# Cross-attention and expert layer: output projection in six fp32r products, its bias on Pool, and the output products in three groups of a step

## Chip, cores, metric

The kernel runs on one core of one Trainium2 chip. The metric is the device time of one execution in microseconds (us). A core has five engines with queues of their own: TensorE (PE; its weight loads are PEld), VectorE (DVE), ScalarE (ACT), GpSimd (POOL) and SyncE (SP, which issues most transfers).

## What is computed

```python
x = x + xattn(layernorm(x), ctx)      # x: 8 x 512 x 256, ctx: 8 x 64 x 128
x = x + ffn(layernorm(x))

def xattn(x, c):                      # 16 heads of 16 channels
    y = softmax(causal(q(x) @ k(x).T * scale)) @ v(x)
    y = y + softmax(qc(x) @ kc(c).T * scale) @ vc(c)
    return y @ Wp + bp                # the output projection, 256 x 256

def ffn(x):                           # 64 experts, top 3, capacity 128
    logits = x @ gate_w + gate_b      # top 3 by token, softmax of the three
    ...                               # first 128 tokens of each expert, gelu(x @ w1 + b1) @ w2 + b2, weighted sum
```

## The kernel before

There are three stages in one launch. `project` makes q, k and v in parts; `attend` does both attentions, the output projection, the second layer norm and the routing; `experts` runs the 64 experts. The stages overlap at their seams only.

`attend` goes in steps. A unit is one batch entry and four heads: 8 x 4 = 32 units, and a step `a` works on several units at once, `a.back(k)` being the unit k steps earlier. All engines' instruction order is written out by hand in a function `step` for each engine, and engines meet at counting semaphores. In one step the units are:

- `a`: scores by query, for the row maxima only (`scores_by_query`, line 856 and around on TensorE; `maxima`, lines 1117 and 1130 on VectorE).
- `m = a.back(1)`: the maxima are split into three bf16 parts on Pool (`split_maxima`), transposed (`maxima_to_rows`, line 879), copied (`copy_maxima`) and sent as extra rows of q by a transfer.
- `b = a.back(2)`: scores by key with the maxima inside (`scores_by_key`, lines 894 and 901), exponentials on ScalarE (line 1048) into `pt`, the causal masks on Pool (`mask`, four blocks j), and the output products of the blocks j = 0 and 1 (`outputs(b, 0)`, `outputs(b, 1)`, line 913).
- `o = a.back(3)`: the output products of the blocks j = 2 and 3, `cross_outputs` (line 922), the transposes to tokens (`outputs_by_token`, line 931), and the division on VectorE (`denominators`, `divide`, lines 1144 and 1148).
- `r[0] = a.back(7)`: a tile of 128 tokens, not a unit: y transposed (`y_by_channel`, line 941), copied by ScalarE (`copy_y`, line 1061), `projection` (lines 952 and 954), `residual` on VectorE (line 1159), the statistics of the norm (line 1246).
- `r[1]`: norm, transpose (line 964), gate logits (lines 972 and 974), the top values and their indices, `compare`.
- `r[2]`: `choose` with the running count `sofar` (line 1185), `places` (lines 980 and 981), `pick`, `place_rows` (to line 1212), and three indirect transfers of Pool into the slot table (`scatter`, line 803).

Each step has 13 slots, `for k in range(13)`. In every slot TensorE issues one group of scores by query and one by key, and then what is hung on that slot: in slot 0 `outputs(o, 2)`, in 1 `outputs(o, 3)`, `y_by_channel` and `places`, in 2 `cross_outputs`, in 3 `maxima_to_rows`, in 5 `projection`, in 6 `outputs_by_token`, in 7 `normal_by_channel`, in 9 `gate_logits` and `outputs(b, 0)`, in 11 `outputs(b, 1)`. VectorE takes one group of maxima in each slot, with its other work in between; ScalarE takes one group of exponentials in each.

The scores have two PSUM banks for each kind. A group waits for the reader of the group two before, `wait(pe, a_max, g - 1)` for the maxima (VectorE) and `wait(pe, b_exp, g - 1)` for the exponentials (ScalarE), g counting the groups from 0. All transposes of `m`, `r[0]` and `r[1]` share one bank (`T_BANK`), and projection, logits and places share another (`R_BANK`). The output products are column-tiled: four heads, each with 32 columns of weights, write four strips of 32 partitions:

```python
for h in range(G):
    mm = pe.matmul(ps[h * HD:(h + 1) * HD, O_BANK, j * P:S], vs[:, a.u, j].rearrange("p o d g -> p (o d g)")[:, h::G],
                   block(j)[:, h, :], start=(j == 0), stop=(j == NT - 1))
```

Pool's order in a step is: `negate`, `split_maxima`, `deviation`, `mask(b, 0)`, `scatter`, `mask(b, 1)`, `add_outputs`, `mask(b, 2)`, `mask(b, 3)`.

Of the kernel before, what the change touches and what calls it, by code (L numbers as in the profile page):

```python
# [5 lines left out]
ALU = mybir.AluOpType  # L6
# [8 lines left out]
P = 128  # L15
# [9 lines left out]
FC = F // P  # L25
BP, GB, ROWS = E, E + 1, E + 2
EPS = 1e-5
# [71 lines left out]
def layer_kernel(nc, x, ctx, Wk, bk, Wq, bq, Wv, bv, Wck, bck, Wcq, bcq, Wcv, bcv, Wp, bp,  # L99
# [12 lines left out]
    with ExitStack() as whole:  # L112
# [13 lines left out]
        with ExitStack() as first:  # L126
            def sb(name, shape, dt):
# [8 lines left out]
            gw_sb = sb("gw_sb", [P, KC, E], F32)  # L136
            bp_sb = sb("bp_sb", [PARTS, C], BF16)
            gb_sb = sb("gb_sb", [PARTS, E], BF16)
            route_weights = [(wp_sb, Wp.rearrange("(c p) n -> p c n", p=P)), (gw_sb, gate_w.rearrange("(c p) n -> p c n", p=P)),
                             (bp_sb, bias_d[:, BP]), (gb_sb, bias_d[:, GB, 0:E])]  # L140
            qk_in = [first.enter_context(nc.semaphore(f"a_qk_in{r}")) for r in range(U)]
# [53 lines left out]
def project(nc, blk, ps, ident, identb, x, ctx, Wk, bk, Wq, bq, Wv, bv, Wck, bck, Wcq, bcq, Wcv, bcv, bp, gate_b, b2, bias_d,  # L195
# [10 lines left out]
    with ExitStack() as st:  # L206
# [115 lines left out]
        def _(pool):  # L322
# [29 lines left out]
            for b in range(B):  # L352
                for n in range(NCH):
# [3 lines left out]
                    if b == 1 and n == 2:  # L357
                        pool.wait_ge(biases_in, 48)
                        pool.tensor_copy(biases_parts[:, 0], biases[:])
                        pool.drain()  # L360
                        pool.tensor_tensor(biases_rest[:], biases[:], biases_parts[:, 0], ALU.subtract)
                        pool.drain()
                        pool.tensor_copy(biases_parts[:, 1], biases_rest[:])
                        pool.drain()
                        pool.tensor_tensor(biases_parts[:, 2], biases_rest[:], biases_parts[:, 1], ALU.subtract).then_inc(biases_ready, 1)
                        pool.wait_ge(biases_ready, 1)
                        pool.dma_start(bias_d.rearrange("i e c -> e i c"), biases_parts[:]).then_inc(init_out, 16)
# [84 lines left out]
        def _(act):  # L452
# [52 lines left out]
            act.wait_ge(biases_zero, 1)  # L505
            act.dma_start(biases[BP:BP + 1], bp.rearrange("(a c) -> a c", a=1)).then_inc(biases_in, 16)
            act.dma_start(biases[GB:GB + 1, 0:E], gate_b.rearrange("(a c) -> a c", a=1)).then_inc(biases_in, 16)
# [106 lines left out]
def attend(nc, blk, ps, ident, identb, qk, cks, vs, cvs, maskb, tri, loads, qk_in, v_in, c_in, route_in, parts_out, v_out,  # L614
# [15 lines left out]
    with ExitStack() as st:  # L630
# [15 lines left out]
        x_in_sb = sb("x_in_sb", [P, 2, C], F32)  # L646
        yT = sb("yT", [P, 2, KC, P], F32)
        x1 = sb("x1", [P, 3, C], F32)
# [32 lines left out]
        xn_out = [sem("xn_out0"), sem("xn_out1")]  # L681
        yT_psum, yT_ready, p_psum, x1_ready = (sem(n) for n in ("yT_psum", "yT_ready", "p_psum", "x1"))
        var_ready, rstd_ready, shift_ready, xn_ready, xnT_psum, xnT_ready = (
# [74 lines left out]
        def _(pool):  # L758
# [20 lines left out]
            def add_outputs(a):  # L779
# [6 lines left out]
                pool.tensor_tensor(y_all[:, a.b % 2, :, a.u * G * D:(a.u + 1) * G * D], parts[0], parts[1], ALU.add).then_inc(y_ready, 1)  # L786

            def deviation(r):
                pool.wait_ge(var_ready, r.s)

                wait(pool, xn_ready, r.s - 2)
                pool.tensor_tensor(rstd[:, r.u % 2:r.u % 2 + 1], base[:, r.u % 2:r.u % 2 + 1], power[:], ALU.pow).then_inc(rstd_ready, 1)
# [14 lines left out]
            def step(a):  # L807
                m, b, o = a.back(1), a.back(2), a.back(3)
                r = [a.back(LAG + k) for k in range(DEPTH)]
                if r[2].exists:  # L810
                    negate(r[2])
                if m.exists:
                    split_maxima(m)
                if r[1].exists:
                    deviation(r[1])
                if b.exists:
                    mask(b, 0)
                if r[2].exists:
                    scatter(r[2])
                if b.exists:  # L820
                    mask(b, 1)
                if o.exists:
                    add_outputs(o)
                if b.exists:
                    mask(b, 2)
                    mask(b, 3)
# [14 lines left out]
        def _(pe):  # L841
# [29 lines left out]
            def maxima_to_rows(a):  # L871
# [3 lines left out]
                if a.back(LAG - 1).exists:  # L875
                    pe.wait_ge(yT_ready, a.back(LAG - 1).s)
                if a.back(LAG + 1).exists:
# [56 lines left out]
            def y_by_channel(r, m):  # L934

                pe.wait_ge(y_ready, U * (r.b + 1))
                wait(pe, mT_ready, min(m.s - 1, TOTAL))
                wait(pe, yT_ready, r.s - 1)
                wait(pe, xnT_ready, r.s - 2)
                for c in range(KC):  # L940
                    mm = pe.transpose(ps[:, T_BANK, c * P:(c + 1) * P], y_all[:, r.b % 2, r.u, c * P:(c + 1) * P], ident[:])
                mm.then_inc(yT_psum, 1)

            def projection(r):
                pe.wait_ge(yT_ready, r.s)

                if r.s == 1:
                    pe.wait_ge(route_in, 16 * 4)
                    pe.wait_ge(consts, 1)
                wait(pe, x1_ready, r.s - 1)  # L950
                wait(pe, place_read, r.s - 2)
                pe.matmul(ps[:, R_BANK, 0:C], one[:], bp_sb[:], start=True, stop=False)
                for c in range(KC):
                    mm = pe.matmul(ps[:, R_BANK, 0:C], yT[:, r.u % 2, c, :], wp_sb[:, c, :], start=False, stop=(c == KC - 1))  # L954
                mm.then_inc(p_psum, 1)

            def normal_by_channel(r, m):
                pe.wait_ge(xn_ready, r.s)

                wait(pe, mT_ready, min(m.s, TOTAL))  # L960
                wait(pe, yT_ready, min(r.s + 1, TOTAL))
                wait(pe, xnT_ready, r.s - 1)
# [20 lines left out]
            def step(a):  # L983
                m, b, o = a.back(1), a.back(2), a.back(3)
                r = [a.back(LAG + k) for k in range(DEPTH)]
                for k in range(NA):
# [4 lines left out]
                    if k == 0 and o.exists:  # L991
                        outputs(o, 2)
                    if k == 1 and o.exists:
                        outputs(o, 3)
                    if k == 1 and a.s == TOTAL + 3:
# [3 lines left out]
                    if k == 1 and r[2].exists:  # L999
                        places(r[2])  # L1000
                    if k == 2 and o.exists:
                        cross_outputs(o)
                    if k == 3 and m.exists:
                        maxima_to_rows(m)
# [6 lines left out]
                    if k == 9 and r[1].exists:  # L1011
                        gate_logits(r[1])
                    if k == 9 and b.exists:
                        outputs(b, 0)
                    if k == 11 and b.exists:
                        outputs(b, 1)
# [12 lines left out]
        def _(act):  # L1029
# [27 lines left out]
            def copy_y(r):  # L1057
                act.wait_ge(yT_psum, r.s)

                wait(act, p_psum, r.s - 2)  # L1060
                act.copy(yT[:, r.u % 2].rearrange("p c n -> p (c n)"), ps[:, T_BANK, 0:C]).then_inc(yT_ready, 1)

# [21 lines left out]
            def step(a):  # L1084
                b, o = a.back(2), a.back(3)
                r = [a.back(LAG + k) for k in range(DEPTH)]
                for k in range(NB):
# [13 lines left out]
                    if k == 7 and r[1].exists:  # L1101
                        copy_normal(r[1])

            unrolled(TOTAL, EXTRA, step)

        @blk.vector
        def _(dve):
# [38 lines left out]
            def divide(a):  # L1146
# [3 lines left out]
                                  ).then_inc(oT_read, 1)  # L1150

            def residual(r):
                dve.wait_ge(p_psum, r.s)
                dve.wait_ge(x_in[r.u % 2], 16 * ((r.s - 1) // 2 + 1))

# [59 lines left out]
            def step(a):  # L1215
# [8 lines left out]
                for k in range(NA):  # L1224
# [8 lines left out]
                    if k == 3 and r[2].exists:  # L1233
                        dve.drain()
                        place_rows(r[2])
                    if k == 4 and m.exists:
                        copy_maxima(m)
                    if k == 6 and r[0].exists:
                        residual(r[0])
# [230 lines left out]
```

## Time and profile before

| | |
|---|---|
| median of 3 runs | 1137.4 us (1133.06 to 1138.84) |
| profiled execution | 1138.47 us, of which the span is 1136.7 us |
| TensorE busy | 1048.1 us, 92% |
| VectorE busy | 771.1 us, 68% |
| ScalarE busy | 729.4 us, 64% |
| GpSimd busy | 567.2 us, 50% |
| granted TensorE clock, mean | 0.961 of full |

The attention stage lies from about 160 to 660 us of the span, the experts from there to the end. Busy times of TensorE are from an instruction's start to the modelled end of its result, so neighbouring ones overlap. A timeline row merges equal instructions in sequence: its time is from the first one's start to the last one's end.

### The profile page before, as it was taken

The numbers are of one execution on the slowest core, as the hardware profiler recorded it, in microseconds if no ns is written. First come the engines' busy times: TensorE is split into PE (matmuls) and PEld (weight loads), VectorE is DVE, ScalarE is ACT, GpSimd is POOL, SyncE is SP. The second block draws the span as 40 slices with busy tenths as digits, with TensorE's granted clock in tenths as the row PEclk, the third lists the DMA queues.
The fourth block names the chain that finished last, engine by engine and source line by source line (L and its number), as shares of the span: only waits on it lengthen the run. The fifth ranks groups of instructions, "written<-read, shape, count | busy, mean of one in ns | idle before, by whom it ended". The sixth has DMA issues, their size and how long they took to land.

```text
span 1136.7 us, 25331 instructions
## 1 busy us (share of the span) xinstructions
PE 1048.1 (92%) x8340; PEld 784.0 (69%) x8340; DVE 771.1 (68%) x1796; ACT 729.4 (64%) x1500; POOL 567.2 (50%) x674
## 2 busy tenths in 40 slices
PE   4888888899999999999998649999999999999996
PEld 3677634445555555555554339999999999999996
DVE  4777486668888888888875426666666666666663
ACT  3677525656666666666665238777777777777773
POOL 2577523325555555555556544433455554655452
PEclk9999969999999999999999559999999999999998
DMA  5678987788889888988849108999999999999992
GB/s 175 186 246 232 284 182 95 103 111 118 133 116 132 122 132 121 132 124 129 123 119 292 56 26 275 335 332 329 331 348 334 336 331 337 334 334 333 332 335 45
DMA packets 212639, 241.30 MB, mean 212 GB/s; under 512 B 53006, under 2 KB 187613, under 8 KB 212547
## 3 DMA queue, kind: packets, MB, share of 16 engines
q1 hardware_dynamic: 195810, 222.05, 76.4%
q0 software_dynamic: 15552, 17.30, 8.0%
q8 instruction: 45, 0.74, 0.3%
q10 hardware_dynamic: 1188, 0.85, 0.3%
q14 instruction: 44, 0.36, 0.1%
HBM read 197.70 MB, written 41.68 MB: 211 GB/s over the span
## 4 chain that ended last, share of the span: by engine, by line
PE 79%; DVE 5%; SPq 4%; issue 3%; DMA 3%; ACT 3%; POOL 2%; DVEq 0%; POOLq 0%; ACTq 0%
PE ps L1354 20%; PE ps L913 7%; PE ps L856 7%; PE ps L1369 6%; PE ps L1371 5%; PE ps L1370 5%; PE ps L901 5%; PE ps L954 3%; PE ps L922 3%; PE ps L931 2%; PE ps L410 2%; DVE masked_scores L1117 2%; PE ps L894 2%; PE ps L974 2%; PE ps L867 1%
## 5 line engine op out<-in xcount | busy, mean ns | idle before, releaser
L1048 ACT ACTIVATE pt<-ps 128x512 f32<-128x512 f32 (+1 forms) x352 | 194.1, 567 | 155.9 <-PE ps L901 155.1
L1320 POOL DMA_INDIRECT out_rows<-yg,tab x64 | 147.1, 2299 | 219.5 <-DMA out_rows<-yg,tab 189.7
L1354 PE MATMUL ps<-xgT,w_sb 128*128 128x128 f32 x2048 | 241.4, 277 | 0.0
L1354 PEld LDWEIGHTS ps<-xgT,w_sb 128*128 128x128 f32 x2048 | 236.0, 194 | 0.0
L1429 DVE TENSOR_TENSOR w_lo<-w_sb,w_hi 128x2048 fp32r<-128x2048 f32 x64 | 146.7, 2293 | 60.2 <-ACT w_hi L1394 60.2
L1394 ACT CAST w_hi<-w_sb 128x2048 fp32r<-128x2048 f32 x64 | 121.5, 1898 | 88.1 <-PE ps L1371 88.0
L1117 DVE CUSTOM_DVE_ANT_0 masked_scores<-ps,tri 128x384 bf16<-128x384 f32 (+1 forms) x256 | 153.5, 619 | 36.0 <-PE ps L856 34.2
L1399 ACT ACTIVATE hT<-ps,b1T 128x128 f32<-128x128 f32 x512 | 146.0, 368 | 25.3 <-PE ps L1354 21.4
L1369 PE MATMUL ps<-w_hi,h_hi 128*128 128x256 f32 x512 | 151.4, 296 | 0.0
L856 PE MATMUL ps<-qk 96*128 96x384 bf16 (+3 forms) x512 | 143.9, 314 | 6.5 <-DVE negm L1130 2.5
L1371 PE MATMUL ps<-w_hi,h_lo 128*128 128x256 f32 x512 | 144.6, 282 | 0.0
L1370 PE MATMUL ps<-w_lo,h_hi 128*128 128x256 f32 x512 | 144.6, 282 | 0.0
L776 POOL TENSOR_SCALAR_AFFINE_SELECT pt<-pt 128x512 f32<-128x512 f32 x128 | 83.1, 650 | 121.8 <-ACT pt L1048 121.5
L901 PE MATMUL ps<-qk 99*128 99x256 bf16 (+3 forms) x512 | 129.1, 303 | 5.6 <-ACT pt L1048 4.2
L1130 DVE TENSOR_REDUCE negm<-ps 128x8 f32<-128x512 f32 (+2 forms) x160 | 109.9, 688 | 29.8 <-PE ps L867 19.3
L803 POOL DMA_INDIRECT slot_table<-row,slot x96 | 97.1, 1011 | 60.0 <-DVE slot L1212 40.3
L1433 DVE TENSOR_TENSOR h_lo<-hT,h_hi 128x512 fp32r<-128x512 f32 x128 | 88.2, 689 | 55.9 <-ACT h_hi L1404 55.9
L856 PEld LDWEIGHTS ps<-qk 96*128 96x128 bf16 x512 | 49.8, 99 | 108.2 <-DVE negm L1117 52.8
L1369 PEld LDWEIGHTS ps<-w_hi,h_hi 128*128 128x128 f32 x512 | 97.6, 191 | 7.7
L913 PE MATMUL ps<-pt,vs 128*32 128x512 f32 (+3 forms) x1024 | 99.0, 459 | 2.4 <-POOL pt L776 2.3
L1370 PEld LDWEIGHTS ps<-w_lo,h_hi 128*128 128x128 f32 x512 | 97.9, 191 | 0.0
L1371 PEld LDWEIGHTS ps<-w_hi,h_lo 128*128 128x128 f32 x512 | 97.8, 191 | 0.0
(156 smaller groups left out, 1796.2 us busy)
## 6 DMA issues: line engine op xcount, KB each, us to landing
w_sb<-in_L_ffn_w SPq DMA_DIRECT2D x128, 1024.0 KB, 7.7
qk_parts<-parts SPq DMA_DIRECT2D x96, 192.0 KB, 4.3
qk<-qk_parts SPq DMA_DIRECT2D x32, 576.0 KB
qk<-qk_parts SPq DMA_DIRECT2D x96, 128.0 KB
qk<-qk_parts SPq DMA_DIRECT2D x96, 64.0 KB
x_sb<-in_x SPq DMA_DIRECT2D x8, 512.0 KB, 5.1
v_rows<-va SPq DMA_DIRECT2D x8, 512.0 KB, 4.7
vs<-v_rows SPq DMA_DIRECT2D x32, 128.0 KB, 7.9
```

What stands on the lines that cost most here:

```text
L856: mm = pe.matmul(ps[:, bank, i * w:(i + 1) * w], qk[0:KQ, a.u, Q, h, t * P:(t + 1) * P], qk[0:KQ, a.u, K, h, 0:w], start=True, stop=(t > 1))
L901: mm = pe.matmul(ps[:, bank, i * WID[j]:(i + 1) * WID[j]], qk[0:KM, a.u, K, h, j * P:(j + 1) * P], qk[0:KM, a.u, Q, h, j * P:S], start=Tru ...
L913: mm = pe.matmul(ps[h * HD:(h + 1) * HD, O_BANK, j * P:S], vs[:, a.u, j].rearrange("p o d g -> p (o d g)")[:, h::G], block(j)[:, h, :], st ...
L1048: act.activation(dst, src, ACT.Exp).then_inc(b_exp, 1)
L1117: dve.tensor_tensor_reduce(out=masked_scores[:, k % 3, 0:w], in0=ps[:, bank, 0:w], in1=tri[:, S - w:S], scale=-1.0, scalar=-LOW, op0=ALU.a ...
L1320: pool.indirect_dma_start(out=out, out_offset=bass.IndirectOffsetOnAxis(ap=tab[:, a.s - 1, 0:1].bitcast(U32), axis=0), in_=yg[:, a.u], in_ ...
L1354: mm = pe.matmul(ps[:, 2 + 2 * (a.u % 2) + n // 4, (n % 4) * P:(n % 4 + 1) * P], w1_sb[:, a.u, c, n * P:(n + 1) * P], xgT[:, a.u % 2, c, : ...
L1369: pe.matmul(bank, h_hi[:, par, n, :], w2_hi[:, par, n, :], start=False, stop=False)
L1370: pe.matmul(bank, h_hi[:, par, n, :], w2_lo[:, par, n, :], start=False, stop=False)
L1371: mm = pe.matmul(bank, h_lo[:, par, n, :], w2_hi[:, par, n, :], start=False, stop=(n == FC - 1))
L1399: act.activation(hT[:, a.u % 2, n, :], ps[:, 2 + 2 * (a.u % 2) + n // 4, (n % 4) * P:(n % 4 + 1) * P], ACT.Gelu, bias=b1T[:, bass.ds((a.b ...
L1429: dve.tensor_tensor(w2_lo[:, par], w2_sb[:, a.u], w2_hi[:, par].bitcast(F32), ALU.subtract).then_inc(w2_split, 1)
```

## The change

- The output projection was a bias product with a row of ones, and two float32 products (recorded as four passes). It becomes six products of fp32r parts: y is split in `yT_hi` and `yT_lo`, the weights in `wp_hi` and `wp_lo`, and hi*hi, hi*lo and lo*hi are added for both halves of the channels. ScalarE's copy now writes `yT_hi`; VectorE makes `yT_lo` by a subtraction, `second_y`, in slot 2 after `pick`. What waited for the copy of y (the projection and the users of the transpose bank) now waits for the subtraction.
- The weights are split once, by ScalarE before its first step and by VectorE in step 4.
- The bias no longer goes through the bf16 parts. It is loaded to all 128 partitions, and Pool adds it to the residual input (`add_bias`), after `deviation` and ahead of `mask(b, 0)`. `residual` waits for that.
- TensorE's order: `outputs(o, 3)` goes from slot 1 to slot 2, directly ahead of `cross_outputs`; `outputs(b, 0)` from slot 9 and `outputs(b, 1)` from slot 11 both go to slot 12; `maxima_to_rows` goes from slot 3 to 4 and VectorE's `copy_maxima` from 4 to 5.

```diff
-            bp_sb = sb("bp_sb", [PARTS, C], BF16)
+            bp_sb = sb("bp_sb", [P, C], F32)
...
-                             (bp_sb, bias_d[:, BP]), (gb_sb, bias_d[:, GB, 0:E])]
+                             (bp_sb, bp.rearrange("(a c) -> a c", a=1).to_broadcast([P, C])), (gb_sb, bias_d[:, GB, 0:E])]
...
-            act.dma_start(biases[BP:BP + 1], bp.rearrange("(a c) -> a c", a=1)).then_inc(biases_in, 16)
...
-        yT = sb("yT", [P, 2, KC, P], F32)
+        yT_hi, yT_lo = sb("yT_hi", [P, 2, KC, P], F32R), sb("yT_lo", [P, 2, KC, P], F32R)
+        wp_hi, wp_lo = sb("wp_hi", [P, KC, C], F32R), sb("wp_lo", [P, KC, C], F32R)
...
+            def add_bias(r):
+
+                pool.wait_ge(x_in[r.u % 2], 16 * ((r.s - 1) // 2 + 1))
+                pool.tensor_tensor(x_in_sb[:, r.u % 2], x_in_sb[:, r.u % 2], bp_sb[:], ALU.add).then_inc(xb_ready, 1)
+
...
                     deviation(r[1])
+                if r[0].exists:
+                    add_bias(r[0])
                 if b.exists:
                     mask(b, 0)
...
                 if a.back(LAG - 1).exists:
-                    pe.wait_ge(yT_ready, a.back(LAG - 1).s)
+                    pe.wait_ge(yT_split, a.back(LAG - 1).s)
...
             def projection(r):
-                pe.wait_ge(yT_ready, r.s)
+                pe.wait_ge(yT_split, r.s)
...
-                pe.matmul(ps[:, R_BANK, 0:C], one[:], bp_sb[:], start=True, stop=False)
-                for c in range(KC):
-                    mm = pe.matmul(ps[:, R_BANK, 0:C], yT[:, r.u % 2, c, :], wp_sb[:, c, :], start=False, stop=(c == KC - 1))
+                u = r.u % 2
+                pairs = [(c, y, w) for c in range(KC) for y, w in ((yT_hi, wp_hi), (yT_hi, wp_lo), (yT_lo, wp_hi))]
+                for i, (c, y, w) in enumerate(pairs):
+                    mm = pe.matmul(ps[:, R_BANK, 0:C], y[:, u, c, :], w[:, c, :], start=(i == 0), stop=(i == len(pairs) - 1))
                 mm.then_inc(p_psum, 1)
...
                     if k == 0 and o.exists:
                         outputs(o, 2)
-                    if k == 1 and o.exists:
-                        outputs(o, 3)
...
                     if k == 2 and o.exists:
+                        outputs(o, 3)
                         cross_outputs(o)
-                    if k == 3 and m.exists:
+                    if k == 4 and m.exists:
                         maxima_to_rows(m)
...
-                    if k == 9 and b.exists:
+                    if k == 12 and b.exists:
                         outputs(b, 0)
-                    if k == 11 and b.exists:
                         outputs(b, 1)
...
-                act.copy(yT[:, r.u % 2].rearrange("p c n -> p (c n)"), ps[:, T_BANK, 0:C]).then_inc(yT_ready, 1)
+                act.copy(yT_hi[:, r.u % 2].rearrange("p c n -> p (c n)"), ps[:, T_BANK, 0:C]).then_inc(yT_first, 1)
...
+            def second_y(r):
+                dve.wait_ge(yT_first, r.s)
+                dve.tensor_tensor(yT_lo[:, r.u % 2].rearrange("p c n -> p (c n)"), ps[:, T_BANK, 0:C],
+                                  yT_hi[:, r.u % 2].rearrange("p c n -> p (c n)").bitcast(F32), ALU.subtract).then_inc(yT_split, 1)
...
             def residual(r):
                 dve.wait_ge(p_psum, r.s)
-                dve.wait_ge(x_in[r.u % 2], 16 * ((r.s - 1) // 2 + 1))
+                dve.wait_ge(xb_ready, r.s)
...
+                    if k == 2 and r[0].exists:
+                        second_y(r[0])
-                    if k == 4 and m.exists:
+                    if k == 5 and m.exists:
                         copy_maxima(m)
+                    if k == 12 and a.s == U:
+                        second_projection()
```

## Rows read from the trace of the kernel before

**Rows 1.** The page: busy time by engine, and the clock in 40 slices.
```profile
PE 1048.1 (92%) x8340; PEld 784.0 (69%) x8340; DVE 771.1 (68%) x1796; ACT 729.4 (64%) x1500; POOL 567.2 (50%) x674
...
PEclk9999969999999999999999559999999999999998
```

**Rows 2.** Stretch, us, then PE, PEld, DVE, ACT, POOL busy, clock, DMA, GB/s.
```profile
350.00:580.00 230.00, 229.11 (x2001) 123.86 (x2000) 196.83 (x640) 146.10 (x321) 127.93 (x224) 1.00 0.84 123
```

**Rows 3.** Timeline, TensorE, one step: start us, us, engine, line, what, count.
```profile
401.49 0.41 PE L867 MATMUL ps<-cks,qk 96*128 96x64 bf16 x8
...
402.17 0.23 PE L856 MATMUL ps<-qk 96*128 96x128 bf16 x1
...
402.64 0.38 PE L901 MATMUL ps<-qk 99*128 99x512 bf16 x1
402.95 0.67 PE L913 MATMUL ps<-pt,vs 128*32 128x256 f32 x8
...
406.58 0.34 PE L856 MATMUL ps<-qk 96*128 96x384 bf16 x1
...
408.10 0.28 PE L952 MATMUL ps<-bp_sb,one 3*128 3x256 bf16 x1
...
409.27 0.33 PE L856 MATMUL ps<-qk 96*128 96x384 bf16 x1
...
410.48 0.38 PE L856 MATMUL ps<-qk 96*128 96x512 bf16 x1
...
412.91 1.09 PE L913 MATMUL ps<-pt,vs 128*32 128x512 f32 x8
...
415.06 0.88 PE L913 MATMUL ps<-pt,vs 128*32 128x384 f32 x8
415.87 0.32 PE L867 MATMUL ps<-cks,qk 96*128 96x64 bf16 x5
```

**Rows 4.** Timeline, VectorE, same step; in brackets the idle time before.
```profile
403.33 0.69 DVE L1130 TENSOR_REDUCE negm<-ps 128x4 f32<-128x512 f32 x1
...
404.57 0.19 DVE L1185 TENSOR_TENSOR sofar<-sofar,chosen 128x64 bf16<-128x64 bf16 x1
...
406.96 0.56 DVE L1117 CUSTOM_DVE_ANT_0 masked_scores<-ps,tri 128x384 bf16<-128x384 f32 x1 [0.43 <-PE ps L856]
...
409.02 0.08 DVE L1117 DVE_READ_ACCUMULATOR2_ANT negm<- 128x1 f32 x1
...
410.12 0.42 DVE L1159 TENSOR_TENSOR x<-ps,x_in_sb 128x256 f32<-128x256 f32 x1
410.90 0.69 DVE L1117 CUSTOM_DVE_ANT_0 masked_scores<-ps,tri 128x512 bf16<-128x512 f32 x1 [0.36 <-PE ps L856]
...
414.99 0.08 DVE L1117 DVE_READ_ACCUMULATOR2_ANT negm<- 128x1 f32 x1
```

**Rows 5.** Timeline, TensorE, expert stage.
```profile
802.59 0.28 PE L1371 MATMUL ps<-w_hi,h_lo 128*128 128x256 f32 x1
802.71 0.28 PE L1369 MATMUL ps<-w_hi,h_hi 128*128 128x256 f32 x1
```

**Rows 6.** Timeline, ScalarE, same step as rows 3.
```profile
406.18 0.37 ACT L1061 COPY yT<-ps 128x256 f32<-128x256 f32 x1
```

**Rows 7.** Timeline, all engines, 599.7 to 600.7 us.
```profile
599.80 0.72 POOL L786 TENSOR_TENSOR y_all<-y 128x256 f32<-128x256 f32 x1
599.86 0.72 DVE L1185 TENSOR_TENSOR sofar<-sofar,chosen 128x64 bf16<-128x64 bf16 x1
```

**Rows 8.** Timeline, GpSimd, same step as rows 3.
```profile
402.99 0.24 POOL L797 TENSOR_SCALAR neg_top<-top 128x1 f32<-128x1 f32 x1 [1.38 <-DVE top_i L1169]
...
404.83 0.57 POOL L792 TENSOR_TENSOR r_rstd<-r_base,r_power 128x1 f32<-128x1 f32 x1
407.94 0.68 POOL L776 TENSOR_SCALAR_AFFINE_SELECT pt<-pt 128x512 f32<-128x512 f32 x1 [2.54 <-ACT pt L1048]
```

**Rows 9.** Timeline, TensorE, the tail of the attention stage.
```profile
630.11 2.08 PE L954 MATMUL ps<-wp_sb,yT 128*128 128x256 f32 x4
```

More of the change, by code:

```diff
@@ L25 @@
 FC = F // P
-BP, GB, ROWS = E, E + 1, E + 2
+GB, ROWS = E, E + 1
 EPS = 1e-5
@@ L357, in _ @@
                     if b == 1 and n == 2:
-                        pool.wait_ge(biases_in, 48)
+                        pool.wait_ge(biases_in, 32)
                         pool.tensor_copy(biases_parts[:, 0], biases[:])
@@ L681, in attend @@
         xn_out = [sem("xn_out0"), sem("xn_out1")]
-        yT_psum, yT_ready, p_psum, x1_ready = (sem(n) for n in ("yT_psum", "yT_ready", "p_psum", "x1"))
+        yT_psum, yT_first, yT_split, p_psum, x1_ready = (sem(n) for n in ("yT_psum", "yT_first", "yT_split", "p_psum", "x1"))
+        xb_ready, wp_first, wp_split = sem("xb"), sem("wp_first"), sem("wp_split")
         var_ready, rstd_ready, shift_ready, xn_ready, xnT_psum, xnT_ready = (
@@ L937, in y_by_channel @@
                 wait(pe, mT_ready, min(m.s - 1, TOTAL))
-                wait(pe, yT_ready, r.s - 1)
+                wait(pe, yT_split, r.s - 1)
                 wait(pe, xnT_ready, r.s - 2)
@@ L944, in projection @@
             def projection(r):
-                pe.wait_ge(yT_ready, r.s)
+                pe.wait_ge(yT_split, r.s)
                 if r.s == 1:
+                    pe.wait_ge(wp_split, 1)
                     pe.wait_ge(route_in, 16 * 4)
@@ L960, in normal_by_channel @@
                 wait(pe, mT_ready, min(m.s, TOTAL))
-                wait(pe, yT_ready, min(r.s + 1, TOTAL))
+                wait(pe, yT_split, min(r.s + 1, TOTAL))
                 wait(pe, xnT_ready, r.s - 1)
@@ L1102, in step @@
                         copy_normal(r[1])
+            act.wait_ge(route_in, 16 * 4)
+            act.copy(wp_hi[:], wp_sb[:]).then_inc(wp_first, 1)
             unrolled(TOTAL, EXTRA, step)
@@ L1150, in divide, with second_projection @@
                                   ).then_inc(oT_read, 1)
+            def second_y(r):
+                dve.wait_ge(yT_first, r.s)
+                dve.tensor_tensor(yT_lo[:, r.u % 2].rearrange("p c n -> p (c n)"), ps[:, T_BANK, 0:C],
+                                  yT_hi[:, r.u % 2].rearrange("p c n -> p (c n)").bitcast(F32), ALU.subtract).then_inc(yT_split, 1)
+            def second_projection():
+                dve.wait_ge(wp_first, 1)
+                dve.tensor_tensor(wp_lo[:], wp_sb[:], wp_hi[:].bitcast(F32), ALU.subtract).then_inc(wp_split, 1)
             def residual(r):
                 dve.wait_ge(p_psum, r.s)
-                dve.wait_ge(x_in[r.u % 2], 16 * ((r.s - 1) // 2 + 1))
+                dve.wait_ge(xb_ready, r.s)
                 if r.s > 3:
```

## The prediction

> **What bounds the kernel now.** The page comes first: TensorE is busy 92% of the span, and its clock is at the full level in nearly all slices, low only around the two seams [rows 1]. The change touches the middle stage alone, so the next view is the busy time of one stretch in it. From 350 to 580 us TensorE is busy 229.1 of 230 us, VectorE 196.8, the others less [rows 2]. "Busy" counts pipelined ends, so the share can't say how much of it is waiting. The timeline of one step does. A step repeats every 14.38 us (401.49 to 415.87 [rows 3]).
>
> In what follows t is 0 where slot 0's first product starts (402.17 [rows 3]), so slot 3 starts at t = 4.41, slot 6 at 7.10, slot 7 at 8.31. TensorE runs in program order, and a slot's scores for the maxima may start only when VectorE has finished the slot two before (two banks). So VectorE is the second candidate: where does it starve, and where is TensorE ahead of it? It stands idle 0.43 us before slot 3, after the cross outputs, and 0.36 us before slot 7, after the eight transposes [rows 4]. From slot 7 it works without a gap until its slot 10 is done: 410.90 to 415.07 = 4.17 us, because the softmax division (after slot 7) and the statistics and the top logit (after slot 9) stand between the maxima. In that time TensorE is not stalled for long: outputs(b, 0), 1.02 us, lies between slots 9 and 10, and outputs(b, 1), 0.81 us, between 11 and 12 [rows 3]. When VectorE ends slot 10 at 415.07, slot 12 follows at 415.87. The 0.80 us between is TensorE working. So in the order of before, TensorE's queue sets the period, and VectorE's longest burst is covered by the two output groups.
>
> **The change, part by part.** All times per step unless said.
>
> Projection. Now a bias product and four float32 passes take 408.10 to 409.27 = 1.17 us [rows 3]. The expert stage has the same form as the new products, 128x256 fp32r behind a 128-column load, at 0.12 us start to start (802.59 to 802.71 [rows 5]). Six make 0.72, and some 0.1 to fill: 0.82. TensorE saves 0.35 us.
>
> Second part of y. ScalarE's copy stays (0.37 us, ended at 406.55 [rows 6]). VectorE gains a subtraction that reads PSUM and SBUF, 128x256: the residual has that shape, 0.42 us [rows 4]. It comes after the pick of slot 2, in front of slot 3, where VectorE idles 0.43 us. It costs nothing as long as that gap is there, 0.42 if it is gone.
>
> Merged groups. The column-tiled groups last 0.67, 0.88 and 1.09 us for 256, 384 and 512 columns: 0.21 us for each 128 columns and 0.25 fixed, of which 0.07 overlaps the next instruction (the 384 one starts at 415.06, the next at 415.87) [rows 3]. So 0.18 us goes with each group. A full product of 512 columns before a group also takes 0.31 us to the group (402.64 to 402.95) where 0.21 would do, some 0.1 more. Putting outputs(o, 3) next to the cross outputs saves 0.14 + 0.09 = 0.23. Putting (b, 0) next to (b, 1) saves 0.17 and makes one run of 1.02 + 0.81 - 0.17 = 1.67 us. Together with the projection: 0.75 us less TensorE work.
>
> The Trainium skill, TensorEngine Tiling (Array Packing), section Tiling Modes, says that changing the tiling mode, and not just the tile, drains TensorE. The fixed 0.18 us agrees. By that rule alone, two tiled runs fewer make a step 0.4 us shorter; with the projection's 0.35 the sum would be 0.75 us less a step, which is rival B's time, where the chain below gives 0.59 more.
>
> What the move uncovers. Now no output group is between slots 9 and 12, and both stand behind slot 12, where VectorE has only slot 12 and the short end of step. Follow the new order from t = 0, each time taking the later of "the engine is free" and "its input is there":
> - TensorE reaches slot 3 at 4.41 - 0.23 = 4.18. VectorE starts it 0.38 later (406.58 to 406.96), at 4.56. The subtraction (input at about 3.9) is over by 4.4.
> - VectorE: slot 3, place_rows, slot 4, to the end of the accumulator read: 406.96 to 409.10 = 2.14, so 6.70.
> - TensorE is through the shorter projection at about 6.4 and waits for that. It starts slot 6 at 6.76 (a hand-over is taken as 0.06, at most the 0.17 from 409.10 to 409.27). So of the projection's 0.35 most is lost.
> - Slot 6, transposes and slot 7's scores to VectorE: 409.27 to 410.90 = 1.63, so 8.39.
> - VectorE's burst: 4.17, so 12.56. On the way TensorE, which is through the gate logits at 10.4, has to wait before its slot 10 for VectorE's slot 8 (10.7), before slot 11 for slot 9 and before slot 12 for slot 10. It starts slot 12 at 12.62.
> - Slot 12 takes 0.68 (401.49 to 402.17), the joined outputs 1.67: next t = 0 at 14.97.
>
> That is 0.59 us more than 14.38, although 0.75 us less is computed. The 1.83 us of outputs leave the place where they covered VectorE's burst, and come where VectorE starves.
>
> Pool's add. 128x256 with two SBUF inputs: 0.72 us, as Pool's other add of this form [rows 7]. It is queued behind the rstd of deviation() and in front of mask(b, 0) and the scatter; Pool has idle time there (rstd ends at 405.40, the next mask waits for exponentials), so nothing behind it is late. But where does it fall? Slot 12 on TensorE to Pool's negate is 1.50 us now, negate to the end of the rstd 2.41 [rows 3, 8]. In the new order the negate comes at 14.15 and the rstd ends at t = 1.6, so the add lies from 1.6 to 2.3. VectorE starts its slot 0 at 0.7, and `sofar` 1.24 later (403.33 to 404.57 [rows 4]), at 1.95, inside the add. Rows 7 show what such an encounter does: `sofar`, 0.19 us otherwise, took 0.72 beside Pool's add and ended 0.06 after it. Then hot_ready comes at 2.4 and places(), which TensorE would start at 2.2, is up to 0.28 late, and slots 2 and 3 with it. The price is 0 to 0.28 us a step; I take 0.20, since the overlap has 0.35 us of margin on one side only. The Trainium skill, SBUF — State Buffer, section SBUF: two separate sides, describes this as an exclusive lock between a GpSimd instruction and a VectorE one with two SBUF inputs. The trace agrees.
>
> Sum. A full step becomes 14.38 + 0.59 + 0.20 = 15.17 us. Twenty-three steps (10 to 32) have all parts: +18.2 us. Steps 4 to 9 have less VectorE work, but the division after slot 7 too; I take half of 0.59 for each, +1.8 (bounds -2.4 and +3.6). In the tail the projection runs at the low clock, and its float32 passes alone last 2.08 us [rows 9]; six products of half that streaming save some 0.9, and the subtraction in front gives 0.4 back, in six steps, and the last two attention steps have fewer drains. Pool's chain of scatters is nearly as long there, so I take -2 (bounds -5 and +1). Splitting the weights once, a wider bias load and one fewer small one lie beside the projection stage and the first steps: 0 (up to +0.5). Total +18. The profiled execution took 1138.5 us (span 1136.7 and 1.8 around it), 1.1 over the median of 1137.4. Forecast: 1137.4 + 18 = 1155 us.
>
> **Rivals.**
> A. Forecast, VectorE's burst uncovered. The size hangs on the two sums: with the add free of charge it is +14, with 0.3 us less in the chain +7; with 0.28 for the add and the full hand-over of 0.17 twice, +26. So 1144 to 1163. For it: each link is a row. Against: the order is worked out for a step that no trace shows.
> B. Faster: drains saved, burst covered. If the chain through VectorE were some 0.8 us shorter than I find (its slot 7 starting that much earlier, since TensorE has less to do before it), TensorE's queue would still set the period. Then each step loses 0.75 us, 23 x 0.75 = 17, and the others some 3 to 5: 1116. Half of it: 1127. It decides at a chain shorter than 14.38, that is, 0.79 us less than I add up. For it: TensorE's 229.1 of 230. Against: slot 7 can't start earlier than slot 4's end allows.
> C. It cancels: the saved work and the new waits are equal, 1132 to 1143. For it: the same as for B, a chain 0.6 to 1.0 us shorter than my sum, with other waits that eat what TensorE saves.
> D. Worse: Pool's masks or the row DMA come late for the joined outputs as well. One more wait of 0.5 us a step gives 1167. Against: masks 0 and 1 are done more than a microsecond before slot 12 ends.
>
> **Chances.** A 0.72, B 0.14, C 0.10, D 0.04. A measurement of this kernel tells 0.5% (5.7 us) from no change. Slower by more takes A and D but for the small end of A, 0.72; within, 0.12; faster, 0.16. The range must leave out no more than 2 in 10: 1130 cuts the deeper half of B, 1164 cuts D and A's far end. A's own range is 1144 to 1163.
>
> **What would show it.** Right: a step of about 15.2 us; TensorE idle before slots 10, 11 and 12 for VectorE's maxima, about 1.1 us in sum; VectorE idle about 1 us before slot 0; three column-tiled runs per step, the last about 1.7 us; projection about 0.8 us, followed by a wait before slot 6; `sofar` much longer than 0.19 us. Wrong: a step under 14.4 us with no waits at slots 10 to 12, or a VectorE burst from slot 7 to 10 clearly under 4.1 us.

## The result and the profile after

The changed kernel takes 1170.1 us (median of 4 runs, 1166.2 to 1178.9) against 1138.1 us for the kernel before (4 runs). The ratio is 1.029, with a 95% interval of 1.025 to 1.033: slower, as forecast, but by 32 us where 18 were forecast, and outside the range of 1130 to 1164. Here and below the times are medians of all executions of a kernel, while the ratios leave out executions that were slow as a whole (over 1.5% above the fastest of their kernel).

The page of the changed kernel, with the busy times and the clock, answers to [rows 1]; the stretch from 350 to 580 us to [rows 2].

```profile
PE 1047.9 (90%) x8372; PEld 788.0 (68%) x8372; DVE 789.8 (68%) x1829; ACT 731.2 (63%) x1501; POOL 589.8 (51%) x706
...
PEclk9999979999999999989999658999999999999999
```

```profile
core 0: us, PE busy (x) PEld busy (x) DVE busy (x) ACT busy (x) POOL busy (x), PEclk, DMA share, GB/s
350.00:580.00 230.00, 215.42 (x1855) 116.54 (x1847) 186.83 (x600) 135.25 (x297) 125.19 (x217) 0.95 0.77 116
```

TensorE's busy time in the whole kernel is the same to 0.2 us (1048.1 and 1047.9), although its work became less. In the middle of the attention stage it was busy 229.1 of 230 us and is now 215.4, and VectorE fell from 196.8 to 186.8. Neither of the two is busier: both wait more, for each other. (At a lower clock the same product counts as busy for longer; the joined run below shows it.) The other new thing stands in the clock row and in the column before the DMA share. Before, the clock was full in the whole stretch (1.00); now it is 0.95, and the slices between the two seams show an 8 and, less plainly, rounded nines.

One step of the changed kernel on TensorE, undisturbed by that (timeline; start, duration, what, idle time before it), which answers to [rows 3]:

```profile
426.27 1.74 PE L921 MATMUL ps<-pt,vs 128*32 128x512 f32 x16
427.95 0.23 PE L864 MATMUL ps<-qk 96*128 96x128 bf16 x1
...
432.29 0.34 PE L864 MATMUL ps<-qk 96*128 96x384 bf16 x1
...
433.63 0.36 PE L964 MATMUL ps<-wp_hi,yT_hi 128*128 128x256 f32 x1
...
434.31 0.28 PE L964 MATMUL ps<-wp_hi,yT_lo 128*128 128x256 f32 x1
434.87 0.34 PE L864 MATMUL ps<-qk 96*128 96x384 bf16 x1 [0.28 <-DVE negm L1127]
...
436.08 0.38 PE L864 MATMUL ps<-qk 96*128 96x512 bf16 x1
...
437.93 0.66 PE L984 MATMUL ps<-gw_sb,xnT 128*128 128x64 f32 x4
438.90 0.39 PE L864 MATMUL ps<-qk 96*128 96x512 bf16 x1 [0.31 <-DVE negm L1127]
...
440.58 0.41 PE L875 MATMUL ps<-cks,qk 96*128 96x64 bf16 x8 [0.33 <-DVE negm L1127]
```

The joined run of `outputs(b, 0)` and `(b, 1)` lasts 426.27 to 427.95 = 1.68 us (worked out beforehand: 1.67). Slot 3 starts 4.34 us after slot 0 (4.18). The six products take 433.63 to 434.43, 0.80 us in the row terms of the forecast (0.82), and behind them TensorE waits for VectorE before slot 6, then before slot 10 (the gate logits start at 437.93 and take 0.59 us to the next start where nothing waits, so they are through at 438.52; slot 10 starts at 438.90) and before slot 12. The brackets give 0.28, 0.31 and 0.33 us. Measured from start to start against the kernel before, the waits before slots 10, 11 and 12 are 0.38, 0.15 and 0.39 us, 0.92 in sum (forecast: about 1.1). From 426.27 to the same place one step later, 441.25, is 14.98 us.

VectorE in the same step, for [rows 4], and Pool, for [rows 8]:

```profile
428.62 0.69 DVE L1140 TENSOR_REDUCE negm<-ps 128x4 f32<-128x512 f32 x1 [1.09 <-PE ps L867]
...
429.86 0.41 DVE L1205 TENSOR_TENSOR sofar<-sofar,chosen 128x64 bf16<-128x64 bf16 x1
...
432.67 0.56 DVE L1127 CUSTOM_DVE_ANT_0 masked_scores<-ps,tri 128x384 bf16<-128x384 f32 x1 [0.19 <-PE ps L864]
...
436.50 0.69 DVE L1127 CUSTOM_DVE_ANT_0 masked_scores<-ps,tri 128x512 bf16<-128x512 f32 x1 [0.27 <-PE ps L864]
...
440.44 0.08 DVE L1127 DVE_READ_ACCUMULATOR2_ANT negm<- 128x1 f32 x1
```

```profile
428.94 0.58 POOL L798 TENSOR_TENSOR r_rstd<-r_base,r_power 128x1 f32<-128x1 f32 x1
429.50 0.71 POOL L792 TENSOR_TENSOR x_in_sb<-x_in_sb,bp_sb 128x256 f32<-128x256 f32 x1
```

The idle time of VectorE is where the forecast put it: 1.09 us before slot 0, behind the joined run. `sofar` takes 0.41 us for 0.19, and ends when Pool's add ends (430.27 and 430.21).

Now the clock. Granted clock in four stretches of 4 us (the column after the five engines), and TensorE's timeline there:

```profile
core 0: us, PE busy (x) PEld busy (x) DVE busy (x) ACT busy (x) POOL busy (x), PEclk, DMA share, GB/s
386.00:390.00 4.00, 3.67 (x25) 2.63 (x24) 3.41 (x14) 3.20 (x7) 1.75 (x2) 1.00 1.19 120
390.00:394.00 4.00, 3.49 (x30) 1.95 (x27) 3.88 (x13) 2.59 (x6) 3.55 (x5) 1.00 0.39 113
394.00:398.00 4.00, 3.87 (x26) 1.09 (x26) 2.05 (x9) 1.04 (x2) 2.50 (x8) 0.57 0.34 87
398.00:402.00 4.00, 4.00 (x51) 2.19 (x47) 3.05 (x9) 2.33 (x6) 0.83 (x2) 1.00 1.14 154
```

```profile
392.45 0.39 PE L864 MATMUL ps<-qk 96*128 96x512 bf16 x1 [0.31 <-DVE negm L1127]
...
394.13 0.51 PE L875 MATMUL ps<-cks,qk 96*128 96x64 bf16 x8 [0.33 <-DVE negm L1127]
...
395.13 2.96 PE L921 MATMUL ps<-pt,vs 128*32 128x512 f32 x16
398.02 0.23 PE L864 MATMUL ps<-qk 96*128 96x128 bf16 x1
```

In this step the clock is at its lower level, 1.2 GHz, for most of the time between 394 and 398 us. The joined run takes 395.13 to 398.02 = 2.89 us there and 1.68 us at 2.4 GHz. What TensorE did before the fall: the step's usual waits before slots 10 to 12, and no longer one. The falls between 170 and 620 us all have this place in the step: each fall comes between 1.1 us before and 0.4 us after the start of the joined run. Why it falls in some steps and holds in others with the same waits is not shown.

Taken from one step's transpose of the maxima to the next one's, the kernel before has steps of 14.38 us in the steady part and nowhere a half-clock stretch between 170 and 620 us. The changed one has 14.98 us in undisturbed steps and 16.2 to 16.7 us in ten others, with one more of 15.57 among the early steps of 13.95. A twelfth half-clock stretch, 612.7 to 616.1 us, lies in the last of these steps (14.92 us), which has no undisturbed neighbour and is not counted among the eleven.

That gives the sum. From the first to the last of these 32 transposes the profile before takes 437.3 us, the one after 466.5: 29.2 us more. Eleven disturbed steps cost 15.4 us over their undisturbed neighbours; the other 13.8 us are the longer step. Ahead of the first and behind the last the two differ by -2.2 and +0.7 us. The span grew by 27.7 us.

### The profile page after: what moved, and what is told of

Same layout as the page of the kernel before. It is cut to its first block, busy times and chain, and to the rows that moved or that the text cites. A ratio compares the mean times of both kernels' runs of the same rounds, so it can differ in the third digit from the quotient of the medians.

```text
span 1164.4 us, 25461 instructions
## 1 busy us (share of the span) xinstructions
PE 1047.9 (90%) x8372; PEld 788.0 (68%) x8372; DVE 789.8 (68%) x1829; ACT 731.2 (63%) x1501; POOL 589.8 (51%) x706
## 4 chain that ended last, share of the span: by engine, by line
PE 67%; DVE 16%; issue 5%; DMA 3%; POOL 3%; ACT 3%; SPq 1%; DVEq 1%; POOLq 0%; ACTq 0%
PE ps L1378 20%; DVE masked_scores L1127 9%; PE ps L921 8%; PE ps L1393 6%; PE ps L1395 5%; PE ps L1394 5%; PE ps L864 5%; PE ps L909 3%; PE ps L930 2%; PE ps L939 2%; PE ps L410 2%; DMA qk_parts<-parts 2%; PE ps L875 1%; PE ps L867 1%; PE ps L1367 1%
## 5 line engine op out<-in xcount | busy, mean ns | idle before, releaser
L921 PE MATMUL ps<-pt,vs 128*32 128x512 f32 (+3 forms) x1024 | 107.3, 520 | 0.0
```

## The experiments

Theory T: moving two outputs out of slots 9 and 11 uncovered VectorE's burst, which makes the step longer, and the waits that this gives TensorE let its clock fall. Its rivals: P, the added work of the projection's new form does it; C, the clock falls for another reason than the waits. None of the kernels leaves out a part of the computation. The ratio is to the kernel before on the same chip. The steps and the half-clock stretches in them are those of the profiled execution, between the first and the last of the 32 transposes; the last step, with one more such stretch in "changed" and in "order alone", is left out.

| kernel | us | ratio, 95% interval | undisturbed step, us | half-clock steps |
|---|---|---|---|---|
| before | 1137 to 1141 | | 14.38 | 0 |
| changed | 1170.1 | 1.029 (1.025 to 1.033) | 14.98 | 11 |
| order alone | 1169.9 | 1.027 (1.021 to 1.034) | 14.87 | 13 |
| projection alone | 1142.2 | 1.003 (1.000 to 1.007) | 14.49 | 0 |
| both (b) outputs back | 1144.3 | 1.007 (1.004 to 1.010) | 14.69 | 0 |
| changed, waits filled | 1153.7 | 1.013 (1.004 to 1.022) | 14.97 | 0 |
| (b) outputs back, add late | 1139.8 | 1.002 (1.000 to 1.004) | 14.47 | 0 |
| outputs(b, 0) back | 1130.0 | 0.993 (0.991 to 0.996) | 14.05 | 0 |
| the same, Pool moves | 1127.4 | 0.991 (0.988 to 0.993) | 14.05 | 0 |
| the same, place_rows late | 1125.2 | 0.991 (0.988 to 0.995) | 13.92 | 0 |
| before in the order of outputs(b, 0) back | 1131.9 | 0.994 (0.990 to 0.997) | 14.15 | 0 |
| the same, Pool moves, place_rows late | 1131.2 | 0.992 (0.989 to 0.996) | 14.16 | 0 |

**The order alone.** The kernel before, with

```diff
-                    if k == 1 and o.exists:
-                        outputs(o, 3)
...
                     if k == 2 and o.exists:
+                        outputs(o, 3)
                         cross_outputs(o)
-                    if k == 3 and m.exists:
+                    if k == 4 and m.exists:
                         maxima_to_rows(m)
...
-                    if k == 9 and b.exists:
+                    if k == 12 and b.exists:
                         outputs(b, 0)
-                    if k == 11 and b.exists:
                         outputs(b, 1)
...
-                    if k == 4 and m.exists:
+                    if k == 5 and m.exists:
                         copy_maxima(m)
```

> The kernel before with the moves of the order alone: outputs(o, 3) ahead of cross_outputs, outputs(b, 0) and outputs(b, 1) behind slot 12, the transpose and copy of the maxima one slot later. Projection, bias and VectorE's other work as before. Theory T (the moved outputs uncover VectorE's burst between slots 7 and 10, and TensorE's waits there let its clock fall now and then): a step of 14.9 to 15.1 us, half-clock stretches in the attention stage, 1160 to 1175 us, about as slow as the whole change. Rival P (the added work on VectorE and Pool, and the longer way to the projection, make it slow; the order alone saves drains): a step of 14.0 to 14.3 us, no half-clock stretch, 1125 to 1136 us.

1169.9 us, and its clock row on the page shows the same dent in the attention stage:

```profile
PEclk9999979999999989989999658999999999999998
```

The new order alone makes all of the harm. P falls. (The order includes `maxima_to_rows` and `copy_maxima` one slot later; the last kernels of the table have that too and are faster than the kernel before, so it isn't what harms.)

**The projection alone.** The changed kernel with the three outputs back in their slots of before. `maxima_to_rows` and `copy_maxima` stay one slot later, as in the changed kernel.

> The changed kernel with all output products back in their slots of before (o, 3 in slot 1; b, 0 in 9; b, 1 in 11): the six-product projection, the subtraction on VectorE and the bias on Pool alone. Theory T: slot 6 waits for VectorE's slot 4 at t = 7.0 instead of 7.10, so the step is 14.2 to 14.4 us, no half-clock stretch, 1132 to 1142 us. Rival P: a step of 14.8 us or more, above 1150 us.

1142.2 us with a step of 14.49: just outside both of T's windows, not the small gain that T allowed, but 0.11 us a step more than before. Part of that could come from the moved transpose and copy of the maxima, which this run keeps. The clean pair is the changed kernel and the order alone (14.98 and 14.87): there the new projection, shorter by 0.37 us on TensorE, and with it the work it adds on VectorE and Pool, gives a step that is 0.11 us longer.

**Both (b) outputs back, (o, 3) left next to the cross outputs.**

> The changed kernel with outputs(b, 0) back in slot 9 and outputs(b, 1) back in 11; outputs(o, 3) stays next to cross_outputs. Theory T: TensorE reaches slot 3 0.23 us earlier and the rest follows up to slot 9 at t = 9.14 in place of 9.48; from there 4.90 us of TensorE work without a wait: a step of 14.04 us, 24 x 0.34 = 8 us less than before, 1128 to 1133 us, no half-clock stretch. Rival P: above 1145 us, as the added work is all there.

1144.3 us: there is no harm of the first kind, but the step is 14.69 us and not 14.04. Both figures had missed, T's and P's. VectorE and Pool show why:

```profile
404.62 0.70 DVE L1225 SCALAR_TENSOR_TENSOR shift<-r_mv,r_rstd 128x1 f32<-128x1 f32 x1 [0.27 <-POOL r_rstd L798]
```

```profile
404.01 0.57 POOL L798 TENSOR_TENSOR r_rstd<-r_base,r_power 128x1 f32<-128x1 f32 x1
404.56 0.73 POOL L792 TENSOR_TENSOR x_in_sb<-x_in_sb,bp_sb 128x256 f32<-128x256 f32 x1
```

`shift` first waits for Pool's rstd, and then takes 0.70 us for 0.16, to the end of Pool's add. With the outputs in slots 9 and 11 VectorE comes earlier to this place than Pool's chain, and the add, which in the changed kernel held up `sofar` by 0.2 us, now holds up `shift` by 0.5.

**Waits filled.** In the changed kernel, ahead of `scores_by_query`:

```diff
+                    if a.exists and b.exists:
+                        fill({10: 6, 11: 2, 12: 6}.get(k, 0))
...
+            def fill(count):
+                for _ in range(count):
+                    pe.matmul(ps[:, T_BANK, 3 * P:4 * P], identb[:], maskb[:], start=True, stop=True)
```

> The changed kernel with 14 useless products a step (128x128 bf16 from constants, into unused columns of the transpose bank, 0.056 us each) ahead of slots 10, 11 and 12 (6, 2 and 6), where TensorE waits for VectorE. Nothing is left out. It takes idle time away from TensorE, not work from VectorE. If the half-clock stretches come from that idle time (theory T): none or nearly none are left, the step stays at 14.98 to 15.1 us, and about 12 x 1.3 = 16 us come back: 1150 to 1157 us. Rival C (the stretches come from the long column-tiled run or from the new products themselves): they stay, 1168 to 1176 us.

1153.7 us. The step is 14.97 us as without the 14 products, and no half-clock stretch is left between the two seams. The clock row of its page, and a step's timeline (line 1030 is the filling):

```profile
PEclk9999969999999999999999559999999999999998
```

```profile
402.17 0.50 PE L1030 MATMUL ps<-maskb,identb 128*128 128x128 bf16 x6
402.65 0.39 PE L864 MATMUL ps<-qk 96*128 96x512 bf16 x1
...
403.10 0.28 PE L1030 MATMUL ps<-maskb,identb 128*128 128x128 bf16 x2
403.26 0.41 PE L875 MATMUL ps<-cks,qk 96*128 96x64 bf16 x8
...
403.94 0.51 PE L1030 MATMUL ps<-maskb,identb 128*128 128x128 bf16 x6
404.33 0.41 PE L875 MATMUL ps<-cks,qk 96*128 96x64 bf16 x8
...
405.00 1.74 PE L921 MATMUL ps<-pt,vs 128*32 128x512 f32 x16
```

Work that is of no use, put where TensorE would stand still, brings back 16 us (profiled spans of 1164.4 and 1148.2 us). C falls, in the sense that neither the long column-tiled run (405.00) nor the new products lower the clock by themselves: both are there as before. But the waits alone don't do it either. The kernel with both (b) outputs back has longer ones, and its clock stays full from 350 to 580 us; the order alone is there for comparison:

```profile
379.17 0.34 PE L864 MATMUL ps<-qk 96*128 96x384 bf16 x1 [0.46 <-DVE negm L1128]
...
448.24 0.20 PE L990 MATMUL ps<-chosen,before 128*128 128x64 bf16 x1 [0.66 <-DVE sofar L1206]
```

```profile
350.00:580.00 230.00, 217.76 (x1980) 121.62 (x1978) 204.53 (x642) 143.08 (x313) 136.59 (x236) 1.00 0.81 122
350.00:580.00 230.00, 220.24 (x1821) 116.22 (x1814) 176.51 (x578) 132.65 (x291) 113.44 (x203) 0.93 0.77 116
```

Of the two stretches (columns as above, the clock ahead of the DMA share) the first is the kernel with the outputs back, the second the order alone: 1.00 and 0.93. TensorE is idle for 0.8 us a step in the one and 0.7 in the other (means of 18 steps), so the sum of idle time doesn't decide it. What the kernels that lose the clock have in common is the place: waits before slots 10 to 12, close together and right ahead of the joined run. Whether the run has a part in it is open, as no run here has these waits without it. The Trainium skill, TensorE: Matmul & The Clock Gate, section Part 1: The HAM clock gate, has under "A second HAM failure mode: psum-queue depth-cycling" a kernel that cycles through PSUM banks and whose TensorE is idle for short times between groups of products, often enough for the clock to swing. This case is of that kind; the waits before slots 10, 11 and 12 (0.92 us in sum) are for VectorE to free one of two PSUM banks.

**The (b) outputs back, and Pool's add one step ahead.**

```diff
-                if r[0].exists:
-                    add_bias(r[0])
...
                     mask(b, 3)
+                if a.back(LAG - 1).exists:
+                    add_bias(a.back(LAG - 1))
```

> The kernel with both outputs(b, ...) back (a step of 14.69 us), and Pool's bias add moved from behind the rstd to the end of Pool's step, one step ahead, where Pool idles 1.4 us. Nothing is left out. There the add stood beside VectorE's shift, which took 0.70 us for 0.16 and had already waited for the rstd. Theory L (a VectorE instruction with two SBUF inputs stands still while Pool works on SBUF): shift is 0.16 us again, 0.5 us a step is won in front of slot 2, some of it lost to other waits: 14.2 to 14.4 us a step, 1130 to 1138 us. Rival (the step is long for another reason, the subtraction in front of slot 3): it stays at 14.6 to 14.7 us, 1141 to 1146 us.

1139.8 us, a step of 14.47. All 25 `shift` instructions before and after the move (min, median and max in ns):

```profile
L1225 DVE SCALAR_TENSOR_TENSOR shift<-r_mv,r_rstd x25: 492/694/700, 243.3 to 596.0; 128x1 f32<-128x1 f32 x25
```

```profile
L1225 DVE SCALAR_TENSOR_TENSOR shift<-r_mv,r_rstd x25: 143/159/160, 240.7 to 590.8; 128x1 f32<-128x1 f32 x25
```

The lock is gone, 0.53 us each; of that the step gets 0.22. The rest goes to other waits of VectorE: 0.12 us more a step for the rstd itself, 0.15 more for TensorE's scores (means of 18 steps). The time is 2 us over the window that was expected, the step just outside it.

**Only outputs(b, 0) back in slot 9.**

```diff
-                    if k == 12 and b.exists:
+                    if k == 9 and b.exists:
                         outputs(b, 0)
+                    if k == 12 and b.exists:
                         outputs(b, 1)
```

> The changed kernel with outputs(b, 0) alone back in slot 9; outputs(b, 1) stays behind slot 12. If the burst of VectorE from slot 7 to 10 is what was uncovered (theory T), the chain behind it is slot 10's end, slot 12, and now outputs(b, 1) alone (0.81 in place of 1.67 us): 14.97 - 0.86 = 14.1 us, plus up to 0.3 where Pool's add holds VectorE up: 14.1 to 14.4 us a step, no half-clock stretch, 1128 to 1139 us. Rival (it is the run behind slot 12 as such, which leaves VectorE without input): half the harm stays, 14.6 to 14.7 us a step, 1142 to 1148 us.

1130.0 us: one call moved takes the ratio from 1.029 to 0.993, some 40 us, and turns the changed kernel into one that is faster than before. TensorE from slot 9 to the next slot 0:

```profile
403.65 1.09 PE L921 MATMUL ps<-pt,vs 128*32 128x512 f32 x8
404.68 0.39 PE L864 MATMUL ps<-qk 96*128 96x512 bf16 x1
...
405.13 0.40 PE L875 MATMUL ps<-cks,qk 96*128 96x64 bf16 x8
...
405.86 0.41 PE L875 MATMUL ps<-cks,qk 96*128 96x64 bf16 x8
...
406.54 0.88 PE L921 MATMUL ps<-pt,vs 128*32 128x384 f32 x8
407.35 0.23 PE L864 MATMUL ps<-qk 96*128 96x128 bf16 x1
```

`outputs(b, 0)` (403.65 to 404.68) again covers the burst, and the wait before slot 12 is some 0.06 us. `outputs(b, 1)` (406.54 to 407.35) lies where VectorE has its end of step to do. The step is 14.05 us, close to the 14.1 that the chain of the forecast gives with 0.81 us in place of 1.67.

**The same with Pool's moves** (add at the end of Pool's step, `deviation` ahead of `split_maxima`, `places` in slot 2).

> As the kernel with outputs(b, 0) back in slot 9, and in addition Pool's bias add at the end of its step, the rstd ahead of the split of the maxima, and places() in slot 2 ahead of outputs(o, 3). Theory T with L: no wait of TensorE for the running count, none of VectorE for the rstd, so the chain of 14.1 us without additions: 14.0 to 14.2 us a step, 1127 to 1133 us. Rival: another wait takes their place, 14.3 us or more, 1136 us or more.

1127.4 us, the step 14.05 as before it. In this order Pool isn't on the chain: `shift` went from 0.53 to 0.15 us at the median, and the step didn't change. What is won is won at the edges, if at all; the two intervals overlap.

**The same with place_rows behind slot 5.**

> As the one with the Pool moves, and place_rows on VectorE behind slot 5 instead of slot 3 (the scatter starts about 1 us later). Then slot 6 on TensorE doesn't wait for 1.1 us of other work between VectorE's slots 3 and 4. VectorE has 13.2 us of work in a step, TensorE some 13.0: 13.6 to 13.9 us a step, 1117 to 1126 us. Rival: the same work stands before slot 7 in any case, so nothing changes: 14.0 to 14.2 us, 1127 to 1133 us.

1125.2 us and 13.92 us a step, between the two expectations. It fits that some of place_rows (1.1 us) stood in the way of slot 6 and most of it would stand before slot 7 anyway, but no run separates the two. By its median this is the fastest kernel of the study, by its ratio level with the one before it: 0.9% under the kernel before (0.5 to 1.2%).

**The order, without the new projection.** The kernel before with the order of outputs(b, 0) back, and then with the Pool moves and place_rows late.

> The kernel before (its own projection, bias and copy of y) with the order that gave a step of 14.05 us with the new projection: outputs(o, 3) next to cross_outputs, outputs(b, 0) in slot 9, outputs(b, 1) behind slot 12. It says what the six products are worth once the order is right. Theory T (the projection's 0.35 us ends in the wait before slot 6, and VectorE and Pool have extra work for it; in both pairs of kernels measured so far it cost 0.11 us a step): 13.9 to 14.0 us a step, 1124 to 1131 us. Rival (without the long waits TensorE's work counts, and the products are worth up to 0.35 us): 14.2 to 14.4 us a step, 1133 to 1140 us.

> As the kernel before with that order, and the rstd ahead of the split on Pool, places() in slot 2, place_rows behind slot 5. With the new projection these moves gave 13.92 us a step. Theory T: 13.6 to 13.9 us, 1117 to 1125 us, the fastest of the set, as VectorE has 0.34 us less work. Rival (TensorE is the bound here, the float32 projection is 0.35 us longer): 14.0 to 14.2 us, 1127 to 1134 us.

14.15 and 14.16 us a step. The first lies between the two expectations, the second is the rival's: here TensorE's queue is the bound (it is idle 0.06 us a step in both). The profiled execution of the second has one half-clock stretch, 582.8 to 586.2 us, behind its last transpose, so the clock can fall once in this order too. In this order the six products are worth 0.10 us a step (14.15 to 14.05), and 0.24 with place_rows late (14.16 to 13.92). The ratios of these pairs (0.994 and 0.993, 0.992 and 0.991) can't be told apart; it is the steps that tell it.

## Why the prediction was wrong in its size

- **The bound and where VectorE starves: right.** Its idle times, the uncovered burst and the place of the new waits are in the trace after, and the order alone and outputs(b, 0) back show that this is the cause of the longer step.
- **The chain: right in its links; that it meets the measured step is in part luck.** It gave 14.97 us without the add and 15.17 with it; an undisturbed step, add included, takes 14.98. Two small errors cancel in the first figure: TensorE reaches slot 3 at 4.34 and not at 4.18, since `places` waits for `sofar`, and VectorE's burst from slot 7 to the end of slot 10 takes 436.50 to 440.52 = 4.02 us and not 4.17. Slot 12 starts at 12.63 (12.62). In the early steps +0.3 was forecast, as half of 0.59 between wide bounds, and +0.31 found.
- **Pool's add: mechanism right, price somewhat high.** `sofar` is 0.40 us at the median for 0.19, as the encounter of [rows 7] had it. I put 0.20 us a step on it. The link it stands in became 0.16 us longer, but the whole step, with the shorter burst, is at 14.98 and not 15.17; what the add alone costs this step, no run separates. With both outputs back it takes 0.53 us on `shift`, of which moving it away wins 0.22. (By its own rows the forecast's negate comes at 12.62 + 1.50 = 14.12 and not 14.15; nothing hangs on it.)
- **The step that failed: the sum had no term for the clock.** It read from [rows 1] that the clock is full in the attention stage and kept that for the changed kernel, while its own working put three waits, 1.1 us in sum, into each step. The trace shows eleven half-clock steps at 1.4 us on average, 15.4 us; the filled kernel gives 16 us back. With this term, and with the measured 0.60 us a step in place of 0.79, 14 + 2 + 15 is 31, less the tail's 2: 29 us, where 28 were profiled and 32 are between the medians. It is also why the upper end, 1164, was too low: it was made from bounds on the chain alone.
- **Projection: right.** 0.80 us on TensorE, and the gain ends in a wait before slot 6 (0.28 us). That the change of the projection even costs 0.11 us in the long order was not forecast; which of its added parts takes that isn't separated.
- **Tail: -2 forecast, +0.7 found.** VectorE in one step of the tail:

```profile
655.29 0.65 DVE L1205 TENSOR_TENSOR sofar<-sofar,chosen 128x64 bf16<-128x64 bf16 x1
655.86 0.68 DVE L1224 SCALAR_TENSOR_TENSOR shift<-r_mv,r_rstd 128x1 f32<-128x1 f32 x1
...
656.79 0.40 DVE L1164 TENSOR_TENSOR yT_lo<-ps,yT_hi 128x256 fp32r<-128x256 f32 x1
...
658.94 0.42 DVE L1179 TENSOR_TENSOR x<-ps,x_in_sb 128x256 f32<-128x256 f32 x1 [0.93 <-PE ps L964]
...
662.81 0.65 DVE L1205 TENSOR_TENSOR sofar<-sofar,chosen 128x64 bf16<-128x64 bf16 x1
```

  The two terms were nearly right: from `places` to the projection it is 0.43 us longer (0.4), the projection 0.7 us shorter (0.9). Missing was the lock: `sofar` takes 0.65 us, beside Pool's rstd, and `shift` 0.68, beside Pool's add. From `sofar` to `sofar` it is 7.52 us there; over the last five such steps it is 36.3 us, and 35.1 in the kernel before. The lock isn't all of it: the filled kernel has it too, and yet takes 441.9 us from its last transpose to its end, where the changed one takes 444.7 and the kernel before 444.0. At this seam the clock is at its lower level for 58.0 us in the changed kernel and for 54.6 in the other two. So a part of this miss is the clock's as well; how much, no run separates.

## What to carry to other kernels

A group of products between two waits isn't only work, it is cover for another engine's burst. Before moving it, add up the chain through the other engine from burst to burst; saved drains and cheaper products count only if that chain is shorter than the queue that sets the period. And where the new order makes TensorE wait several times in a row, add a term for its clock even if each wait is short, or put the cover back. The same idle time spread over a step cost no clock here, so look at where the waits lie and not only at their sum. Useless products in the waits are a quick test of which part of a loss is the clock's.

## What the runs showed of the hardware

- The granted clock fell to half in 11 of the steps of a kernel in which no single wait of these steps is over 0.4 us, and in none with the same waits filled. It fell in no step of the kernel with both outputs back, which has single waits of up to 0.66 us.
- Joining two column-tiled groups, of 512 and 384 columns, saves 0.15 us: 1.68 us in one run, 1.02 and 0.81 apart.
- Two VectorE instructions with two SBUF inputs took longer beside Pool's 128x256 addition, and ended within 0.06 us of its end: `sofar` 0.40 for 0.19 us, `shift` 0.69 for 0.16 us. Moving the addition away won 0.22 us a step with both outputs back, and nothing with outputs(b, 0) alone back.
